# A mixer and routed-expert kernel: query and key products dealt anew over the four steps of a group

## The diff under test

One table is dealt anew. The products themselves, their number and that of all jobs stay the same; the orders of the jobs on TensorE and ScalarE, and with them the banks, follow the table.

```diff
-FILL = ([], ["q0", "q1"], ["q2", "q3", "k0", "k1"], ["k2", "k3", "gates", "dec"])
+FILL = ([], ["q0", "q1", "q2"], ["q3", "k0", "k1", "k2"], ["k3", "gates", "dec"])
```

## The program it belongs to

```python
h = layernorm(x) * (1 + ca) + sa
xn = layernorm(h) * ln_g + ln_b
x_t = xn @ W_up_l.T + b_up_l;  r_t = xn @ W_up_r.T + b_up_r
x_c = silu(causal_conv_feat(x_t, conv_w, conv_b))
q = x_c @ W_q.T + b_q;  k = (x_c @ W_k.T + b_k) / 8;  v = x_t @ W_v.T + b_v
x_skip = x_c @ W_skip.T + b_skip
i_pre, f_pre = soft_cap(x_c @ W_i.T + b_i), soft_cap(x_c @ W_f.T + b_f)
o = sigmoid(x_t @ W_o.T + b_o)
# a scan over the tokens, 8 heads of 64:
m_t = max(f + m, i)
c = exp(f - m_t + m) * c + exp(i - m_t) * outer(v, k);  n likewise with k
h = o * (c @ q) / max(sum(n * q), 1)
x = x + ga * (((layernorm_heads(h) + x_skip) * silu(r_t)) @ W_down.T + b_down)
# second block: layernorm, router (softmax, top 6 of 40), experts
```

## The kernel as it stood

| | |
|---|---|
| median of 3 runs | 1288.26 us (1286.17 to 1290.35) |
| profiled execution: time, span | 1285.98 us, 1284.2 us |
| mean granted TensorE clock | 0.93 |
| TensorE matmul busy | 1118.9 us, 87% of the span |
| VectorE busy | 954.1 us, 74% |
| ScalarE busy | 554.8 us, 43% |
| GpSimd busy | 497.8 us, 39% |
| chain that ended last | PE 46%, DVE 21%, issue 18%, POOL 8% |
| from 200 to 780 us (mixer): PE, DVE, ACT busy | 552.8, 462.6, 298.5 of 580.0 us |
| granted clock from 200 to 780 us | 0.95 |

### Its profile

How to read it: one execution, slowest core, us unless ns; L and a number is a source line. 1 busy time by engine, 2 the same in 40 slices (tenths; PEclk the granted TensorE clock), 3 DMA queues, 4 the chain that set the end, 5 groups by cost and what they waited for, 6 DMA issues and landing times.

```text
span 1284.2 us, 25738 instructions
## 1 busy us (share of the span) xinstructions
PE 1118.9 (87%) x7606; PEld 684.8 (53%) x7607; DVE 954.1 (74%) x2388; ACT 554.8 (43%) x1211; POOL 497.8 (39%) x490
## 2 busy tenths in 40 slices
PE   6649999899899989989989989995279989998984
PEld 2215655566566556556556655654145555555552
DVE  6373785985986897797798698888757756666767
ACT  2515546546634635636535734551412223333321
POOL 0524234333342323324224323221299834444346
PEclk9869999899989989989989989986589989999997
DMA  9101010110101002002001001131534212322235
GB/s 369 47 0 42 1 33 18 35 51 18 34 18 52 26 10 68 18 18 69 18 18 58 28 18 51 36 108 59 172 110 126 76 27 43 47 49 43 39 94 180
DMA packets 62495, 74.79 MB, mean 58 GB/s; under 512 B 11188, under 2 KB 54844, under 8 KB 61636
## 3 DMA queue, kind: packets, MB, share of 16 engines
q1 hardware_dynamic: 55220, 63.64, 15.3%
q0 software_dynamic: 6144, 8.92, 4.2%
q10 hardware_dynamic: 1040, 1.05, 0.2%
HBM read 47.37 MB, written 26.49 MB: 58 GB/s over the span
## 4 chain that ended last, share of the span: by engine, by line
PE 46%; DVE 21%; issue 18%; POOL 8%; ACT 2%; DVEq 2%; DMA 2%; SPq 1%; POOLq 0%; ACTq 0%
PE bank L516 19%; PE bank L1025 7%; PE bank L897 4%; PE bank L1035 3%; PE bank L1059 3%; PE bank L880 2%; POOL arena L1461 1%; PE bank L858 1%; PE bank L889 1%; POOL consts L1453 1%; PE bank L753 1%; DVE arena L1992 1%; PE bank L772 1%; DVE mod L1958 1%; POOL arena L1464 1%
## 5 line engine op out<-in xcount | busy, mean ns | idle before, releaser
L516 PE MATMUL bank<-arena 128*128 128x512 f16 (+3 forms) x2592 | 526.1, 357 | 29.1 <-DVE arena L1854 18.2
L516 PEld LDWEIGHTS bank<-arena 128*128 128x128 f16 (+1 forms) x2592 | 245.8, 100 | 277.8 <-DVE arena L1854 19.1
L1025 PE MATMUL bank<-arena 128*128 x720 | 174.8, 386 | 19.6 <-issue 15.8
L1413 POOL TENSOR_TENSOR arena<-arena 128x512 f32<-128x512 f32 x31 | 39.4, 1271 | 334.6 <-DVE arena L1658 319.7
L1952 DVE SCALAR_TENSOR_TENSOR arena<-bank,gate_w,arena 128x256 f32 x240 | 104.6, 476 | 27.9 <-issue 24.9
L1025 PEld LDWEIGHTS bank<-arena 128*128 x720 | 68.6, 99 | 89.9 <-issue 27.6
L1035 PE MATMUL bank<-arena 128*128 x720 | 88.9, 274 | 1.8 <-issue 1.0
L1035 PEld LDWEIGHTS bank<-arena 128*128 128x128 f16 x720 | 70.2, 98 | 24.6 <-issue 4.8
L897 PE MATMUL bank<-arena 128*128 128x65 f32 x512 | 77.0, 313 | 0.0
L1347 ACT ACTIVATE arena<-bank 128x512 f32<-128x512 f32 x60 | 35.9, 598 | 90.1 <-PE bank L1025 90.1
L1188 ACT ACTIVATE arena<-arena 128x512 f32<-128x512 f32 x32 | 20.2, 632 | 123.9 <-DVE arena L1649 123.9
(11 more groups left out here) (269 smaller groups left out, 2099.2 us busy)
## 6 DMA issues: line engine op xcount, KB each, us to landing
arena<-in_ew SPq DMA_DIRECT2D x32, 384.0 KB, 3.0
arena<-in_x SPq DMA_DIRECT2D x10, 512.0 KB, 5.1
res_dram<-arena SPq DMA_DIRECT2D x9, 512.0 KB, 3.4
arena<-res_dram SPq DMA_DIRECT2D x32, 128.0 KB, 2.1
tok_dram<-arena SPq DMA_DIRECT2D x32, 128.0 KB, 1.9
tok_rows<-arena SPq DMA_DIRECT2D x32, 128.0 KB, 1.8
x_res<-arena SPq DMA_DIRECT2D x32, 128.0 KB, 1.8
arena<-x_res SPq DMA_DIRECT2D x8, 512.0 KB, 4.8
```

The costliest lines, as they stand in the source:

```text
L516: mm = eng.matmul(o, xa if w_moving else wa, wa if w_moving else xa, start=start and n == 1, stop=stop and n == last)
L1025: mm = pe.matmul(o, row_of(w[wi][:, :, at:at + EI]), tok_groups[:, bass.ds(g, 1), xi, k, :, :].rearrange("p g b n -> p (g b) n"), start=(n ...
L1413: nc.gpsimd.tensor_tensor(o, o, mh_g, ALU.mult).then_inc(out_chain, 1)
```

## On the chip

Change in run time: -1.3%.

The changed kernel took 1271.58 us (median of 4 runs, 1270.62 to 1272.36) against 1288.21 us: ratio 0.987, 95% interval 0.9853 to 0.9888. That is 16.6 us less, where 16 were forecast.

The account below looks back on a forecast made before the run. TensorE was taken to bound the mixer, except around step 2 of each group, where VectorE does. Six steady groups give 15 us and the first about 1: 1288.3 - 16 = 1272 us, range 1265 to 1280.

Parts of the forecast that it names:

- q2 fills 2.65 of the 3.46 us, and the clock stays high: Step 2, wait before L880: q2 ahead of it leaves 0.8 us, so step 2 ends some 2.8 us earlier.
- Only half arrives: Step 3's scores: of up to 5.4 us a group, most likely half; they begin near 577.4 in place of 579.19.
- The next group's first scores: Group's end: with VectorE 1.2 us earlier, dec's bank lets them begin at 597.5 in place of 600.07, 2.5 us.
- the steady group: Mixer: 2.5 us gained in each of six such groups, 15 us in all.
- The forecast's own case for a slower kernel: Waits before step 3's scores and at group's end each drop the clock: 1 us lost a group, 1294 us; slower 0.04.
- The first group: First group of the mixer: about 1 us gained, beside the six steady groups.
- If the clock still falls, 1.6 us a group remain: Clock falling despite the change: a gain of 1.6 us a group remains, 1278 us.

## Review

### Why the prediction was right

The kernel gained 16.6 us (1288.21 to 1271.58), and 16 were forecast.

Main cause, shown: TensorE's clock is kept behind the wait in step 2. Before, TensorE waited 3.4 us there in each group for VectorE, which was busy with the next group's gate recurrences, and in the group read it ran the next 8.2 us at a granted clock of 0.58, near the lower level (1.2 GHz). With q2, one of the query products, moved ahead of the wait it waits 0.8 us and runs at 1.00. With the order of the products as before and 12 matmuls of throw-away work put into that wait, the kernel took 1273.17 us, most of the gain (2.95 us a group, where the change gained 3.40). The Trainium skill's page "TensorE: Matmul & The Clock Gate", section "What's actually happening", says that the clock is low by default and that activity releases it. The traces agree: 3.4 us of idling was followed by 0.58, and 0.8 us in the same place by 1.00.

Point by point ("the group read" is the one group whose rows the forecast used):

- "q2 fills 2.65 of the 3.46 us, and the clock stays high": right (a wait of 0.84 us, then 1.00). The stretch from T2 to T3, the transposes of the token tile in steps 2 and 3, fell by 5.5 us on average, from 33.66 to 28.11.
- "Only half arrives, since step 3's scores need banks that ScalarE frees behind VectorE's row maximum": right, and to 0.1 us in the group read (577.37 against 577.4). With q2 moved alone, TensorE came there one product earlier and waited 3.4 us, the clock fell again, and the kernel took 1279.33 us. So k2, the key product that the change moves from step 3 into step 2, is what fills this second wait.
- "The next group's first scores need the bank that dec, the last product of a group, leaves, and so begin 2.5 us earlier": right in the group read (597.20 against 597.5 us).
- Mis-sized, in opposite directions: the steady group. It gained 3.4 us and not 2.5, as the group read was the mildest of the six. From T2 to T3 it took 32.53 us where the mean was 33.66, because the clock fell later there: over the 8.2 us behind the wait it was 0.58, and 0.50 to 0.51 in the other five. Against that, the forecast had no clock fall at dec's bank; behind dec's bank TensorE waited 1.8 us in five of the six groups, and in three of these it fell, at 1.6 us each. The forecast's own case for a slower kernel named this, at 3.4 us each, so it was seen but not put into the likeliest case. With 6 matmuls of throw-away work in that wait, on top of the change, a group took 0.67 us less and the kernel 1262.79 us.
- Missing from the sum: all that stands behind the steady groups. Of 20.4 us ahead at the last dec, 3.3 were gone when the mixer's last transposes ran, and 13.7 were left at the end. This is no fixed cost of the change: the last group took 107.05 us in the changed kernel's profile, and 103.09 in that of the same kernel with VectorE work added in step 0; its cause stays open. The first group gained 0.9 of the 1 us forecast, but began 0.9 us later. So six groups at 3.4, less these losses, came near the sum of six at 2.5 and one at 1 partly by luck.
- "If the clock still falls, 1.6 us a group remain": the forecast gave no working for the 1.6, and no run had this case.
- The forecast kept the two moves together, rightly: k2 moved alone made the kernel 5.5 us slower (1293.54 us), q2 alone 8.7 us faster, both together 16.6. The two don't add up, as each fills or opens a wait that the other depends on.

What limits the changed kernel was tested too: 1.3 us more work of VectorE in step 2 lengthened the group by 1.1 us, and the same work in step 0 made it no slower (1269.13 us). The 1.1 us are 1.0 of longer wait ahead of step 3's scores and 1.6 of clock lost behind it, less 1.4 gained at the end of the group. So VectorE decides when step 3's scores begin. In steps 0 and 1 TensorE sets the pace: its mean times from T0 to T1 and from T1 to T2 were the same to 0.02 us in every kernel, but for the 2.6 us of the product that was put in.

### What to carry to other kernels

Where an engine is busy 95% of a stage and yet runs some of it at half clock, look for the one wait ahead of the low stretch and ask what independent work can stand in front of it. Here 12 matmuls whose results are thrown away took only time that TensorE would have waited, and the clock behind them gave 2.95 us a group back. The Trainium skill's page "Perfetto Trace Analysis", section "Matmul Optimizations", advises to run matmuls back to back in batches. The runs agree: with these 72 matmuls more the kernel took 1273.17 us against 1288.03. When work moves earlier, follow it to the next buffer that the engine needs and who frees it, since that is where the gain stops; and average over several rounds of the loop before putting a number on a clock fall.

### What the runs showed of the hardware that was not expected

- At the start of a group of the changed kernel TensorE waited 1.77 to 1.84 us for dec's bank, in five groups. In three of them a clock of 0.55 or 0.56 over the next 3.8 us followed, and in the other two no fall: in the one shown the scores took 1.16 us and not 1.94.

```profile
292.72 0.39 PE L845 MATMUL bank<-mask,ident 128*128 128x512 f16 x1 [1.78 <-ACT arena L1173]
...
293.71 1.16 PE L858 MATMUL bank<-arena 64*128 64x128 f32 x16
```

- Waits of one length cost different amounts: behind 3.4 us ahead of the state products, T2 to T3 took 32.5 to 34.1 us in the kernel before; behind 3.4 us ahead of the scores, with q2 moved alone, 29.0 to 30.6 us, where 27.6 would be left without a fall (28.1 less the 0.5 by which the scores begin sooner).
- With more VectorE work in step 2, a wait of 2.3 us ahead of step 3's scores was followed by a clock of 0.55 to 0.63 over the next 4 us in six groups of six; in the changed kernel 1.3 us in the same place were followed by 1.00 in six of six.
- 72 matmuls more made the kernel 15 us faster than before.
